# Six of eight key-value groups written out on three engines instead of looped

### What does this kernel compute?

```python
def _L0_attn_ref(hidden_states, scales_q, ..., qw_o):
    q = _dequant_matmul(hidden_states, qw_q, scales_q).reshape(b, s, NH, HD).transpose(0, 2, 1, 3)
    k = _dequant_matmul(hidden_states, qw_k, scales_k).reshape(b, s, NKV, HD).transpose(0, 2, 1, 3)
    v = _dequant_matmul(hidden_states, qw_v, scales_v).reshape(b, s, NKV, HD).transpose(0, 2, 1, 3)
    ...
    scores = jnp.einsum('bhqd,bhkd->bhqk', q, k) / math.sqrt(HD)
    scores = jnp.where(causal[None, None], scores, jnp.finfo(scores.dtype).min)
    attn = jax.nn.softmax(scores.astype(jnp.float32), axis=-1).astype(q.dtype)
    ctx = jnp.einsum('bhqk,bhkd->bhqd', attn, v)
    return _dequant_matmul(ctx, qw_o, scales_o)
...
x = x + _L0_attn_ref(_L0_cond_ref(x, itok_B_0_15, L0_cond_weights), ...)
x = x + _L0_ffn_ref(_L0_cond2_ref(x, itok_B_0_7, _lenS, ...), ...)
```

### Which lines change?

The loop over groups 1 to 6 is replaced by six written-out copies of its body in the programs of VectorE, ScalarE and TensorE, so that `g` is a Python number in each copy. Instructions of work, their order and their semaphores are the same. The loop in the DMA queue's program stays as it is.

```diff
@@ VectorE
             group(0, first=True)
-            with dve.Fori(1, NKV - 1) as g:
+            for g in range(1, NKV - 1):
                 group(g)
             group(NKV - 1, last=True)
@@ ScalarE
             group(0, first=True)
-            with act.Fori(1, NKV - 1) as g:
+            for g in range(1, NKV - 1):
                 group(g)
             group(NKV - 1, last=True)
@@ TensorE
             group(0, first=True)
-            with pe.Fori(1, NKV - 1) as g:
+            for g in range(1, NKV - 1):
                 group(g)
             group(NKV - 1, last=True)
```

### What does the profiler show before the change?

The page is one execution under the profiler, slowest core; times in us unless marked ns, Lnnn a source line. Parts: engine busy times, 40 slices in busy tenths (PEclk is TensorE's granted clock), DMA queues, the critical chain, the costliest instruction groups (busy, mean ns, idle before and its releaser), DMA issues. The chain is left out here.

```text
span 1877.1 us, 38670 instructions
## 1 busy us (share of the span) xinstructions
PE 1719.7 (92%) x14186; PEld 933.8 (50%) x14186; DVE 1601.2 (85%) x2719; ACT 1405.0 (75%) x2372; POOL 60.2 (3%) x50
## 2 busy tenths in 40 slices
PE   5779899998999999999999999999999978999989
PEld 4544445544454445445544554554545545555544
DVE  5898999998989898989998999899998987856542
ACT  4558888988898889888898888888988875433410
POOL 0200000000000000000000000000000001111100
PEclk8899999999999999999999999999999999999999
DMA  7420111021102010301020012102013111100001
GB/s 220 146 77 1 47 46 47 1 63 20 46 1 80 3 46 8 73 13 36 16 65 25 25 35 47 47 1 57 24 52 106 47 57 57 68 23 35 24 34 45
DMA packets 118725, 87.65 MB, mean 47 GB/s; under 512 B 12012, under 2 KB 110708, under 8 KB 118516
## 3 DMA queue, kind: packets, MB, share of 16 engines
q1 hardware_dynamic: 117876, 84.76, 15.2%
q10 hardware_dynamic: 640, 0.13, 0.0%
HBM read 76.49 MB, written 8.39 MB: 45 GB/s over the span
## 5 line engine op out<-in xcount | busy, mean ns | idle before, releaser
L1360 ACT ACTIVATE pj<-pj,ratio 128x512 f32<-128x512 f32 x865 | 574.3, 682 | 107.1 <-PE pj L1703 100.6
L1701 PE MATMUL pj<-hid,wts 128*128 128x512 f16 x1024 | 393.0, 384 | 73.1 <-DVE pj L842 25.0
L1703 PE MATMUL pj<-hid,wts 128*128 128x512 f16 x1024 | 391.4, 382 | 0.0
L1369 ACT ACTIVATE sbk<-sbk,wts 128x512 f32<-128x512 f32 x384 | 261.3, 680 | 19.9 <-PE sbk L1770 14.5
L1369 ACT ACTIVATE sa<-sa,wts 128x512 f32<-128x512 f32 x384 | 260.4, 678 | 15.8 <-PE sa L1770 15.7
L1701 PEld LDWEIGHTS pj<-hid,wts 128*128 128x128 f16 x1024 | 100.2, 98 | 233.0 <-ACT pj L1360 60.9
L1713 PEld LDWEIGHTS tp<-wts,hid 128*128 128x128 f16 x3072 | 182.9, 98 | 31.7 <-issue 3.4
L1713 PE MATMUL tp<-wts,hid 128*128 128x128 f16 x3072 | 193.7, 220 | 0.5
L1703 PEld LDWEIGHTS pj<-hid,wts 128*128 128x128 f16 x1024 | 100.9, 99 | 78.6 <-issue 2.1
L1360 ACT ACTIVATE ex<-ex,ratio 128x512 f32<-128x512 f32 x193 | 127.8, 662 | 2.7 <-PE ex L1703 0.3
L742 DVE SCALAR_TENSOR_TENSOR work<-pj,ratio,cos_t 128x512 f32<-128x512 f32 x128 | 95.6, 747 | 35.4 <-PE pj L1703 26.0
(11 more groups left out here) (254 smaller groups left out, 3091.1 us busy)
## 6 DMA issues: line engine op xcount, KB each, us to landing
wts<-qo_d SPq DMA_DIRECT2D x64, 256.0 KB, 3.1
y<-x_d SPq DMA_DIRECT2D x7, 2048.0 KB, 8.0
wts<-qq_d SPq DMA_DIRECT2D x35, 256.0 KB, 3.1
int_even<-qq_d SPq DMA_DIRECT2D x29, 256.0 KB, 2.9
out_d<-y SPq DMA_DIRECT2D x11, 512.0 KB, 2.6
work<-qv_d SPq DMA_DIRECT2D x16, 256.0 KB, 6.9
work<-sv_d SPq DMA_DIRECT2D x16, 256.0 KB, 8.9
hid<-wb_d SPq DMA_DIRECT2D x4, 1024.0 KB, 8.9
```

Source lines behind the costliest of these rows:

```text
L1360: act.activation(unit_bank[u][:, :], unit_bank[u][:, :], ACT.Copy, scale=ratio[:, KT * u + j:KT * u + j + 1]).then_inc(u_scaled[u], 1)
L1369: act.activation(out_bank[t % 2][:, :], out_bank[t % 2][:, :], ACT.Copy, scale=o_ratio[:, REP * t + h:REP * t + h + 1]).then_inc(o_scaled[ ...
L1701: mm(bank[:, :], w_int[:, u, j, :], hid[:, 0, j, CH * c:CH * (c + 1)], start=j == 0, stop=False, skip_group_check=True)
L1703: mm(bank[:, :], w_int[:, u, j, :], hid[:, 1, j, CH * c:CH * (c + 1)], start=False, stop=True, skip_group_check=True).then_inc(u_done[u], 1)
```

### What were the times without the change?

| | before |
|---|---|
| median of 3 runs | 1877.34 us (1872.0 to 1882.56) |
| span of the profiled execution | 1877.1 us |
| instructions in the profile | 38670 |
| TensorE matmul busy | 1719.7 us, 92% |
| VectorE busy | 1601.2 us, 85% |
| ScalarE busy | 1405.0 us, 75% |
| instruction fetch, two DMA queues | 127 packets, 2.08 MB, 0.5%; 82 packets, 0.67 MB, 0.1% |
| TensorE clock granted, from slice 3 of 40 on | 0.9 or more of full speed |

### What did the forecast say?

The prediction took TensorE, 92% busy, to bound the kernel in the eight groups. Removing five jumps at 2.7 us each takes 13.5 us from 1877.3 us, about 1864 us, between 1856 and 1874 us 8 times in 10.

### What happened to the run time?

Change in run time: -0.93%.

The kernel with the six groups written out takes 1859.43 us (median of 5 runs, 1857.58 to 1860.47) against 1877.34 us (1871.0 to 1882.82): a ratio of 0.9907, 95% interval 0.9888 to 0.9926. It is 17.9 us faster, and its runs lie within 2.9 us of each other where those of before spread over 11.8 us.

The account below looks back on a forecast made before the run.

Parts of the forecast that it names:

- the pause at the jump is the time to bring in code: TensorE's five idle times put down to issue, 12.9 us in all, are waits for code after jumps back.
- the arithmetic on registers is worth nothing: Inside the loop, nothing added for register arithmetic: TensorE's idle time outside the jumps is put down to VectorE's results.
- none of the engines can use the time of another: At the jumps TensorE, VectorE and ScalarE pause together, so the whole pause lies on the path.
- a jump costs 2.7 us: Each jump back between groups costs 2.7 us of progress; five give 13.5 us.
- six copies of the code could run the engines into fetches: Two 2.7 us pauses in each of six groups add 32.4 us, about 1896 us; slower by over 0.5%: chance 0.05.

### Why was the prediction right in its direction and short in its size?

The main cause of the outcome is TensorE's five jumps back to the head of its loop, and at each of them the wait for code. With TensorE alone written out the kernel took 1861.44 us, with VectorE and ScalarE alone 1876.77 us, and with all three loops kept but the jump announced ahead 1860.03 us; before it took 1877.3 us and after the change 1859.4 us. The forecast was 1864 us: 13.5 us to go, where 17.9 us went.

- That the pause at the jump is the time to bring in code: right. With one added instruction in each pass that announces the jump, the loop keeps every jump and all its arithmetic on registers, and the pauses of 2.3 to 2.8 us are gone. In the trace before, at each of the five jumps, a packet of 16384 B of instructions starts 0.3 to 0.4 us ahead of TensorE's pause of 2.33 to 2.79 us and is in 1.7 to 1.9 us before its first matmul. The profile page before shows 127 packets on the first instruction queue and 82 on the second, the page after 114 and 52; with TensorE alone written out they are 114 and 82, with the other two alone 127 and 52, so that the first queue moves with TensorE and the second with the others.
- That the arithmetic on registers is worth nothing: right, within 0.2 us a group. From VectorE's reciprocal in group 6, the loop's last pass, to that in group 7, where no jump stood between, 175.4 us passed before and 175.2 us after.
- That none of the engines can use the time of another, since all pause together: this step missed. VectorE still paused 5 times for up to 1.9 us and ScalarE for up to 2.3 us with TensorE alone written out, and the kernel took 1861.4 us, only 2.0 us more than with all three (the two ranges of runs, 1860.07 to 1862.61 and 1857.58 to 1860.47, meet). TensorE had eight matmuls whose banks were free, 0.22 us each, and they covered most of those pauses. TensorE's pause alone was on the path almost in full; since it was, this miss did not move the forecast.
- That a jump costs 2.7 us: this is the term that was mis-sized. It was the difference between two stretches of two groups each, one with two jumps (358.1 us) and one with one jump (355.4 us). The jumps are not alike: in the first stretch one cost 4.7 and one 2.8 us, in the second the one cost 4.7 us, so that the difference gave the price of a cheap one. The 175.4 us from group 6 to group 7, without a jump, taken from each of the other five times from group to group would have given all five, 2.9, 2.7, 4.5, 2.8 and 4.6 us, about 17.5 us, and 1860 us in place of 1864 us.
- What makes two of them dear is TensorE's clock: behind the third and the fifth jump it was granted at half for 3.41 us, in which matmuls of 512 columns start 0.43 us apart for 0.22 us, and these two cost 1.8 to 2.4 us more than the others (4.7 against 2.3 to 2.9 us). Two more traces agree: with two groups a pass, the time from group to group was 179.7 us over the one jump with such a fall and 178.2 us over the other; with VectorE and ScalarE alone written out, 179.8 us over the one with a fall and 177.8 to 178.1 us over the other four.
- That six copies of the code could run the engines into fetches, which the prediction named as the way to a slower kernel: they did not. After the change, from 279 to 1349 us, no matmul and no instruction of VectorE or ScalarE stands behind idle time of "issue", for which the profile names no releaser.

### What carries over to other kernels?

Idle time of "issue", for which the profile names no releaser, that comes once a pass on the busiest engine is worth looking up in the timeline: if it stands at the loop's jump, write that engine's loop out, or announce the jump, which here brought the same (1860.0 against 1859.4 us) without writing the body out. The loops of the engines that have slack can stay; here they cost some 2 us. And the price of something that happens a few times is read from each time by itself against a stretch without it, not from the difference of two stretches that both hold it.

### What did the runs show of the hardware?

At two of the five jumps of the trace before the pause had a second price, 1.8 to 2.4 us. A TensorE that was granted its full clock and then stood idle for 2.2 to 2.8 us was granted half of it for 3.41 us around its restart in two of five cases in the trace before, in one of five with VectorE and ScalarE alone written out, and in one of two with two groups a pass; the fall began between 0.4 us before the first matmul and 1.0 us after it. Why these four pauses and not the other eight is not shown.

The kernels in which TensorE takes five late jumps spread over 9.9 us (16 more runs of the kernel before, 1871.29 to 1881.14) and 11.6 us (10 runs); those without spread over 2.5 to 3.6 us (4 or 5 runs each), and the one with two late jumps over 3.4 us (7 runs). That these falls of the clock make the spread is likely, since two of them cost some 4 us and none stands in groups 1 to 6 of any trace without TensorE's pauses. The mean granted clock of each run points the same way: of the 16 runs the four under 1873 us had 0.988 or 0.989, the twelve from 1875.18 us on 0.983 to 0.985. But the runs of the written-out kernel had 0.984 to 0.988 within 2.9 us, so that falls elsewhere move this mean too, and only one execution of each kernel was traced: it was argued, not shown.
